# The dots of a duo's second tile in one piece, followed by four picks in a row

### What does this kernel compute?

```python
e = stack([tbl_f[ids[:, f]] for f in range(26)], axis=1)
combined = concatenate([dense[:, None, :], e], axis=1)      # (2048, 27, 128)
inter = einsum('bfd,bgd->bfg', combined, combined)[:, IU0, IU1]
h = concatenate([dense, inter, dense], axis=1)              # 607 columns
h = maximum(h @ W_top1 + b_top1, 0)                         # 512
h = maximum(h @ W_top2 + b_top2, 0)                         # 256
y = h @ W_top3
```

### What was edited?

On TensorE, VectorE and ScalarE alike, the loop over the eight dot groups of tile 2u+1 no longer takes a pick after every second group. The groups run first, and the same picks follow in a row, until three are left for the turns behind them.

```diff
 # TensorE
                 for k in range(GROUPS):
                     dot_group(2 * u + 1, k)
-                    if k % 2 == 1 and len(left) > 3:
-                        pick(left.pop(0))
+                while len(left) > 3:
+                    pick(left.pop(0))
 # VectorE
-                for k in range(GROUPS):
-                    if k % 2 == 1 and len(left) > 3:
-                        compare(left.pop(0) + 2)
+                while len(left) > 3:
+                    compare(left.pop(0) + 2)
 # ScalarE
                 for k in range(GROUPS):
                     dot_group(2 * u + 1, k)
-                    if k % 2 == 1 and len(left) > 3:
-                        picked(left.pop(0))
+                while len(left) > 3:
+                    picked(left.pop(0))
```

### What does the profiler show before the change?

One profiled execution on the slowest core, in us unless ns is written; L12 is line 12 of the kernel. 1 busy time (PEld: TensorE's weight loads), 2 busy tenths in 40 slices (PEclk: granted clock), 3 DMA queues, 4 the chain that ended last, 5 costly groups with the idle time before them and its releaser, 6 DMA issues.

```text
span 435.0 us, 7353 instructions
## 1 busy us (share of the span) xinstructions
PE 389.3 (89%) x2832; PEld 345.3 (79%) x2832; DVE 187.8 (43%) x180; ACT 164.2 (38%) x361; POOL 282.4 (65%) x297
## 2 busy tenths in 40 slices
PE   1878977799999989999999989999899989999947
PEld 1767976698898879888798879988798969988735
DVE  7797743503474126802376035822367034700100
ACT  3434334143444234343344334442443434353402
POOL 7887777777777777777777777776777747500000
PEclk9999989699999999999999999999999999999969
DMA  8911323332233321432234322433234312411030
GB/s 307 370 36 51 92 53 101 78 88 56 66 100 78 92 68 50 114 91 66 65 95 86 87 64 59 111 75 84 56 87 90 91 30 68 100 16 33 3 64 0
DMA packets 41938, 36.14 MB, mean 83 GB/s; under 512 B 30872, under 2 KB 34088, under 8 KB 41904
## 3 DMA queue, kind: packets, MB, share of 16 engines
q0 software_dynamic: 9216, 18.89, 16.5%
q1 hardware_dynamic: 30553, 14.45, 12.6%
q10 hardware_dynamic: 2135, 2.33, 1.5%
HBM read 30.09 MB, written 5.55 MB: 82 GB/s over the span
## 4 chain that ended last, share of the span: by engine, by line
PE 75%; POOL 13%; issue 6%; ACT 2%; DMA 2%; DVE 1%; SPq 1%; ACTq 0%; DVEq 0%; POOLq 0%
PE pick_ps L297 24%; PE dot_ps L318 21%; POOL rows L256 13%; PE dot_ps L329 9%; PE feat_ps L272 6%; PE dot_ps L357 6%; PE dot_ps L324 3%; PE ids_ps L280 2%; PE dot_ps L363 2%; DVE feats L432 1%; ACT feats L521 1%; PE pick_ps L329 1%; DMA rows<-in_tbl,idx 1%; SPq L215 1%; DMA pairs<-scratch 0%
## 5 line engine op out<-in xcount | busy, mean ns | idle before, releaser
L256 POOL DMA_INDIRECT rows<-in_tbl,idx x288 | 279.6, 971 | 94.1 <-issue 85.2
L443 DVE TENSOR_TENSOR onehot<-ids_ps,row_of 128x1024 fp32r<-128x1024 f32 x128 | 151.1, 1222 | 152.1 <-PE ids_ps L280 149.8
L297 PE MATMUL pick_ps<-onehot,parts 128*128 128x256 f32 x1024 | 157.1, 298 | 9.4 <-ACT parts L511 7.1
L297 PEld LDWEIGHTS pick_ps<-onehot,parts 128*128 128x128 f32 x1024 | 133.1, 194 | 18.6 <-issue 9.7
L318 PE MATMUL dot_ps<-feats 128*107 128x104 f32 x1024 | 107.3, 263 | 14.3 <-ACT feats L521 8.2
L318 PEld LDWEIGHTS dot_ps<-feats 128*107 128x107 f32 x1024 | 103.0, 175 | 18.2 <-issue 16.4
L521 ACT COPY feats<-pick_ps 128x128 f32<-128x128 f32 x128 | 43.1, 454 | 126.8 <-PE pick_ps L297 126.8
L531 ACT COPY dots<-dot_ps 107x416 f32<-107x416 f32 x128 | 64.7, 506 | 52.6 <-PE dot_ps L318 51.5
L432 DVE COPY feats<-feat_ps 128x512 f32<-128x512 f32 (+1 forms) x40 | 26.5, 662 | 63.3 <-PE feat_ps L272 63.3
L272 PE MATMUL feat_ps<-ident,rows 128*128 128x128 f32 x304 | 42.9, 278 | 10.0 <-DVE feats L432 5.1
L329 PE MATMUL dot_ps<-pairs,w1p 120*128 120x256 f32 (+1 forms) x180 | 45.4, 387 | 5.9 <-DMA pairs<-scratch 5.9
(11 more groups left out here) (26 smaller groups left out, 48.2 us busy)
## 6 DMA issues: line engine op xcount, KB each, us to landing
scratch<-dots SPq DMA_DIRECT2D x64, 84.5 KB
rows<-in_tbl,idx POOLq DMA_INDIRECT x288, 2.5
dots<-in_picked SPq DMA_DIRECT2D x3, 512.0 KB, 7.0
dots<-in_picked ACTq DMA_DIRECT2D x3, 512.0 KB, 8.0
rows<-in_dense SPq DMA_DIRECT2D x16, 64.0 KB
dense_t<-in_dense_t SPq DMA_DIRECT2D x8, 128.0 KB, 2.4
w1p<-in_w1p SPq DMA_DIRECT2D x1, 768.0 KB, 13.6
feats<-in_picked SPq DMA_DIRECT2D x1, 512.0 KB, 11.8
```

The lines of the kernel that those rows point to most:

```text
L256: pool.indirect_dma_start(out=rows[:, t % 2, slot, :], out_offset=None, in_=tables[f][:, :], in_offset=bass.IndirectOffsetOnAxis(ap=idx[:, ...
L297: mm = pe.matmul(pick_ps[g % 2][:, 0:COLS], parts[:, k, part, half * HALF + c, :], onehot[:, (2 * g + half) % 4, c, :], start=(half == 0 a ...
L443: nc.vector.tensor_tensor(onehot[:, (2 * g + half) % 4, :, :], ids_ps[g % 2][:, 0:COLS].unsqueeze(1).broadcast_to([P, HALF, COLS]), row_of ...
```

### How long did it take before?

| what | value |
|---|---|
| time, median of 3 runs | 436.62 us (435.82 to 436.76) |
| profiled execution: its own time | 436.83 us |
| profiled execution: span | 435.0 us |
| PE busy | 389.3 us (89%) |
| DVE busy | 187.8 us (43%) |
| ACT busy | 164.2 us (38%) |
| POOL busy | 282.4 us (65%) |
| compare (line 443), VectorE | x128, mean 1222 ns |
| copy of a dot group (line 531), ScalarE | x128, mean 506 ns |
| chain that ended last | PE 75%, POOL 13%, issue 6% |
| PE waits for pairs from scratch | 5.9 us in all, once |

### Did it help?

Run time stayed within half a per cent, up by 0.48%.

| what | before | after |
|---|---|---|
| time, median of 7 runs each | 435.82 us (434.85 to 436.76) | 437.90 us (437.26 to 439.32) |
| ratio to before, 95% interval | | 1.0048 (1.0028 to 1.0068) |
| profiled execution: its own time | 436.83 us | 437.31 us |
| profiled execution: span | 435.0 us | 435.5 us |
| compare, VectorE, mean | 1222 ns | 1222 ns |

The kernel became slower by 2.1 us, with the interval clear of no change.

A forecast was written before the change was run, and what follows sets the result against it. TensorE was taken to bound the stretch. The dots in one piece add 0.35 us in each of six duos, 2.1 us, and duo 0 some 0.1 us; the forecast was 438.7 us, range 437.2 to 440.2.

The forecast's parts named there:

- The mechanism: Odd tile's dots: with two dot banks, group n waits for ScalarE's copy of group n - 2; picks between hid that.
- TensorE bounds the stretch: In the duos, the waits run almost unbroken through TensorE's matmuls, so only TensorE time added or removed per duo counts.
- 0.35 us a duo, times six: Duos 1 to 6: the odd tile's dots take 6.57 instead of 6.22 us in one piece, 2.1 us in all.
- 0.1 us more from duo 0: Duo 0, which moves one pick and already ran six dot groups in a row, adds some 0.1 us.
- The shortage of VectorE: Four picks in a row: compares need 9.8 us against 9.3 us of TensorE; the 0.5 us shortage should be absorbed.
- Earlier stores and pair loads: Dots end about 6.6 us earlier, so stores and pair loads come earlier too; given nothing in the time.
- The way to the other side: In the duos, seamless picks and earlier pair loads hide or repay the loss: about 436.3 us; no separate chance given.

### Why was the prediction right?

Forecast were 438.7 us and a slowdown of 2.1 us over the 436.62 us known then; measured were 437.90 us against 435.82 us, also 2.1 us slower, ratio 1.0048 (1.0028 to 1.0068). The mechanism was right; that the two sizes agree to a tenth is luck, as told below.

**The main cause.** The dots of a duo's second tile, the odd tile, go through two PSUM banks: TensorE fills one while ScalarE empties the other. A tile is eight groups of matmuls, in the trace 64 records, here 64 dots. TensorE alone needs 1.50 us for two groups; the round of one group's matmuls, a copy of 0.51 us and the handing over of the bank takes some 1.60 us for two groups. With a pick of 2.33 us on TensorE after every second group, ScalarE caught up in time and the loop cost nothing. In one piece it is paid: 64 dots took 6.56 us in place of 6.22 us, in each of six duos, and the starts of the single records show the added time at every second group. This was shown from both sides. With four banks for these dots the changed kernel took 435.61 us, and with the copy halved (half of the dots left out) it took 435.42 us; in both, the 64 dots in a row took 6.24 us. The same four banks in the kernel before left the pieces between its picks at their length, and the two orders then ended 0.2 us apart (435.39 us with the old order), where with two banks they lay 2.1 us apart.

**TensorE bounds the stretch**, so that what its matmuls gain in length is the kernel's loss. Right. The chain of waits ran through its matmuls before and after, and the delay of the dots showed almost whole in the time from the start of the odd tile's dots to the start of the next tile's, which grew by 0.24 to 0.32 us a duo.

**0.35 us a duo, times six**, for the dots in one piece. The step was right and its size a little high. The dots lost 0.34 us, but the four picks in a row gave back 0.05 us (9.24 us against 9.29 us for the four between dots), so 0.29 us a duo were left. The duos sum to 1.7 us in the profile, not 2.1 us. The 0.4 us between that and the medians is within the interval of the ratio, which spans 1.2 to 3.0 us, and no run settles it. But 31 later runs of the kernel before had a median of 436.27 us, and against those the changed kernel's 437.90 us are 1.6 us more. So some 1.7 us is the likelier cost.

**0.1 us more from duo 0**, where one pick moves. Right in size, but wrong to add to the time. In the kernel before with the copies halved from tile 3 on, whose duo 0 is the old one, its dots and pick took 8.57 us, and in the changed kernel 8.66 us, both at a granted clock of 1.00. But TensorE then waits for gathered rows, until 77.62 us before and 77.71 us after, and a delay ahead of that wait only makes the wait shorter.

**The shortage of VectorE.** The forecast was that the eight compares for four picks in a row need 9.8 us against 9.3 us of picks, and that the lead of two picks absorbs it. There was hardly a shortage: the eight ran in 9.29 us, against 9.24 us of picks. The 9.8 us added up eight records of 1.22 us, but these overlap: the compares started some 1.15 us apart, as two in a row did in the kernel before. TensorE didn't wait for them: a pick took 2.31 us, against 2.32 us before.

**Earlier stores and pair loads.** Nothing was given for them, and nothing showed: TensorE waits for pairs once in either kernel, in the last duo, 5.9 us before and 5.2 us after. In the profiles of the four experiments this wait was 5.0 to 5.7 us, so the difference can't be put down to the change.

**The way to the other side**, that picks back to back and earlier loads repay the loss, came true for 0.05 us a duo, from the picks; nothing more was seen.

The Trainium skill advises, in "Perfetto Trace Analysis", section "Matmuls", to rotate independent matmul groups through different PSUM banks, so that emptying one overlaps the next group's matmuls. The traces agree, and add the size: over two banks the overlap was whole with a copy of 0.34 us (64 dots in 6.24 us) and fell short by 0.32 us a tile with a copy of 0.51 us (6.56 us), beside groups of 0.75 us.

### What carries over to other kernels?

Other work on the producing engine between groups that share a few buffers is slack for the engine that empties them; taking it away brings out a loop that the old order hid. Compare the same work in the two orders before moving it: here the kernel before already held rows of 64 dots at 6.56 us beside split ones at 6.22 us. A wait of a tenth of a microsecond inside a row of matmuls stood in no list of waits here, only in the row's length and in the starts of its single records. The cure tried here was two more banks that other work had left idle. Durations of an engine's records can overlap: eight compares of 1.22 us took 9.29 us in a row, so what a row takes is read from its starts.

### What did the runs show of the hardware?

TensorE waits 3.9 us for rows early in the kernel. When it works again, from 77.6 us on, the granted clock is 0.50, the lower of its two levels (1.2 GHz). In the profiled execution of before it stayed there until almost 83 us, in that of after until about 80.5 us. The mean from 77.6 to 85 us was 0.64 and 0.80, and the next row of dots began at 86.50 and 85.49 us, a difference as large as half of what the change cost.

The other four profiles tell that this goes with the clock and not with the order of dots and picks. In the old order the mean was 0.74 with four banks and 0.70 with half copies, and the row began at 85.84 and 86.00 us; in the new order it was 0.64 and 0.59, and the row began at 86.54 and 86.86 us. The lower the mean clock, the later the row, in all six.

A single profiled pair would have shown the change at 0.5 us; the medians of seven runs, and the durations behind that stretch, gave 2.1 and 1.7 us.
